# The start of a fused attention and feed-forward kernel: first weight loads ungated, x loads and two statistics moved

**Trace summary.** One profiled execution on the slowest core, in us unless ns is written; L12 is line 12 of the kernel. 1 busy time (PEld: TensorE's weight loads), 2 busy tenths in 40 slices (PEclk: granted clock), 3 DMA queues, 4 the chain that ended last, 5 costly groups with the idle time before them and its releaser, 6 DMA issues.

```text
span 1459.3 us, 20429 instructions; the slowest of 8 cores (1455.5 to 1459.3 us)
## 1 busy us (share of the span) xinstructions
PE 1412.3 (97%) x7274; PEld 670.7 (46%) x7274; DVE 647.6 (44%) x1168; ACT 394.0 (27%) x659; POOL 33.3 (2%) x47
## 2 busy tenths in 40 slices
PE   4899999999999999999999999999999999999997
PEld 2345545554554455444444444444444444444443
DVE  2164554555454345245246246246245245245245
ACT  2234334333433333312302301301301301301310
POOL 2000000000000010000000000000000000000000
PEclk9999999999999999999999999999999999999998
DMA  8994443434333535513012012012012102102102
GB/s 144 196 209 111 112 110 90 108 76 113 87 80 66 123 92 189 181 66 105 5 65 95 15 62 89 23 56 85 34 43 95 36 31 107 37 23 87 37 16 86
DMA packets 51137, 123.58 MB, mean 85 GB/s; under 512 B 3680, under 2 KB 18144, under 8 KB 50016
## 3 DMA queue, kind: packets, MB, share of 16 engines
q1 hardware_dynamic: 32944, 84.54, 17.1%
q0 software_dynamic: 18096, 37.75, 14.6%
HBM read 113.89 MB, written 46.14 MB: 110 GB/s over the span
## 4 chain that ended last, share of the span: by engine, by line
PE 93%; DMA 4%; DVE 1%; issue 1%; POOL 0%; ACT 0%; SPq 0%; DVEq 0%; ACTq 0%; POOLq 0%
PE pD L287 30%; PE pO L391 15%; PE pS L391 15%; PE pD L269 13%; PE pD L278 8%; PE pD L296 8%; DMA wq<-w_qkv 3%; PE pS L323 1%; PE pS L320 1%; PE pT L334 1%; PE pO L345 1%; PE pT L308 1%; DMA xs<-x 1%; POOL wq L784 0%; DVE acc L671 0%
## 5 line engine op out<-in xcount | busy, mean ns | idle before, releaser
L414 ACT ACTIVATE hrl<-pD 128x512 bf16<-128x512 f32 x256 | 153.1, 598 | 348.8 <-PE pD L287 340.9
L612 DVE TENSOR_TENSOR hsb<-hrl 128x512 bf16<-128x512 bf16 x256 | 108.3, 425 | 297.1 <-ACT hrl L414 297.0
L269 PE MATMUL pD<-xnT,wq 128*128 128x512 bf16 x1024 | 228.6, 382 | 4.6 <-DMA wq<-w_qkv 3.3
L287 PE MATMUL pD<-xnc,fcA 128*128 128x512 bf16 x1024 | 223.1, 379 | 0.0
L287 PE MATMUL pD<-xnc,fcB 128*128 128x512 bf16 x1024 | 222.3, 379 | 0.0
L269 PEld LDWEIGHTS pD<-xnT,wq 128*128 128x128 bf16 x1024 | 100.6, 98 | 127.8 <-issue 10.3
L287 PEld LDWEIGHTS pD<-xnc,fcB 128*128 128x128 bf16 x1024 | 100.0, 98 | 121.0
L287 PEld LDWEIGHTS pD<-xnc,fcA 128*128 128x128 bf16 x1024 | 100.1, 98 | 119.5
L278 PE MATMUL pD<-wq,xnT 128*128 128x512 bf16 x528 | 122.5, 386 | 7.0 <-DMA wq<-w_qkv 7.0
L496 ACT ACTIVATE gsb<-acc 128x1024 bf16<-128x1024 bf16 x32 | 33.8, 1056 | 336.6 <-DVE acc L671 336.5
L605 DVE SCALAR_TENSOR_TENSOR stt<-bo,pD 128x512 bf16<-128x512 f32 x60 | 41.2, 687 | 169.2 <-PE pD L296 169.2
(11 more groups left out here) (63 smaller groups left out, 872.8 us busy)
## 6 DMA issues: line engine op xcount, KB each, us to landing
xi<-x SPq DMA_DIRECT2D x32, 512.0 KB, 4.5
out<-xi SPq DMA_DIRECT2D x32, 512.0 KB, 3.0
xt<-x SPq DMA_DIRECT2D x24, 512.0 KB, 3.7
xn_sc<-xnT SPq DMA_DIRECT2D x8, 1024.0 KB, 6.3
st_sc<-stt SPq DMA_DIRECT2D x32, 256.0 KB, 2.5
wpr_sc<-w_projT POOLq DMA_DIRECT2D x16, 512.0 KB, 5.9
xnc<-xn_sc SPq DMA_DIRECT2D x8, 1024.0 KB, 7.1
sti<-st_sc SPq DMA_DIRECT2D x32, 256.0 KB, 4.7
```

What stands on the lines that cost most here:

```text
L269: mm = E.matmul(bank[:], A["wq"][:, base: base + 128], xnT[:, kc, c0: c0 + 512], start=(kc == 0), stop=(kc == 7))
L287: mm = E.matmul(bank[:], A["fcA" if part < 16 else "fcB"][:, w0: w0 + 128], A["xnc"][:, x0: x0 + 512], start=(kc == 0), stop=(kc == 7))
L414: E.activation(dst, pD[n % 3][:], AF.Relu if kind == "fc" else AF.Copy).then_inc(a_d, 1)
L612: E.tensor_tensor(A["hsb"][:, c0: c0 + 512], hr, hr, ALU.mult).then_inc(v_h, 1)
```

**Starting point.**

- measured time, median: 1460.74 us
- the profiled execution: 1460.96 us, span 1459.3 us on its slowest core (1455.5 on its fastest)
- TensorE busy: 1412.3 us, 97%
- VectorE, ScalarE busy: 647.6 us (44%), 394.0 us (27%)
- chain that ended last: TensorE 93%, DMA 4%
- 0 to 13 us: TensorE idle
- 13 to 25 us: TensorE busy 4.05 us
- 25 to 56 us: TensorE busy 30.55 us, granted clock 1.00
- 56 to 65 us: TensorE busy 2.03 us, granted clock 0.82
- 95 to 110 us: TensorE busy 13.75 us, granted clock 0.89

**Reference program.**

```python
xn = layernorm(x)                                   # over 1024 channels, eps 1e-5
# attention in windows of 4 rows, stride 2, 8 heads
qkv = xn @ w_qkv                                    # 1024 x 3072
win = qkv[:, idx]; q, k, v = split(win, 3)
attn = softmax(einsum('bnqhd,bnkhd->bnhqk', q, k) / 32)
y = (attn @ v) @ w_out + b_out
s = zeros.at[:, idx].add(y)                         # overlap-add
# feed-forward with spikes
h = square(relu(xn @ W_fc.T)); y = h @ W_proj.T     # 1024 -> 4096 -> 1024
mem = 0; 5 times: mem = 0.9 * mem + y - (mem > 1); spk = mem > 1
g = silu(sum(spk) / 5)
out = x + s * g
```

**Patch.** GpSimd's first weight piece no longer waits for x tile 2; w_out, issued behind the six pieces, now waits for x tile 8. SyncE waits for piece 2 (was 3) before x tiles 4 and 5, and for piece 3 (was 4) before tiles 6 and 7. VectorE takes the statistics of tile 8, normalises it, and takes the statistics of tile 9 ahead of step 0, not behind its softmax; the statistics of tile 10 and the normalising of tile 9 stay in step 0. ScalarE's reciprocal deviations follow.

```diff
@@ scalar_engine
                 rstd(4 + (n - 15) // 2)
+        rstd(8)
         for i in range(NA):
...
             if i not in EARLY:
                 evacuate(BEFORE[i][0])
+                if i == 0:
+                    rstd(9)
                 exps(i)
             for n, g in enumerate(BEFORE[i][0 if i in EARLY else 1:]):
-                if n == 1 and 0 < i and i + 10 < NT:
+                if n == 1 and i + 10 < NT:
                     rstd(i + 10)
                 evacuate(g)
-            if i == 0:
-                rstd(8)
             take_weights(i)
-            if i == 0:
-                rstd(9)
-                rstd(10)
@@ vector_engine
         take_xn(7)
+        statistics(8)
+        normalise(8)
+        statistics(9)
         E.wait_ge(d_c, 32)
         for i in range(NA):
             compact(i)
...
             spread(i)
-            if i == 0:
-                statistics(8)
-                normalise(8)
-                statistics(9)
-                normalise(9)
-                statistics(10)
...
-            if 1 <= i and i + 10 < NT:
+            if i + 10 < NT:
                 statistics(i + 10)
-            if 1 <= i and i + 9 < NT:
+            if i + 9 < NT:
                 normalise(i + 9)
@@ sync_engine
         for t in range(4, 8):
             if t % 2 == 0:
-                E.wait_ge(d_w[3 + (t - 4) // 2], 16)
+                E.wait_ge(d_w[2 + (t - 4) // 2], 16)
             load_x(t)
@@ gpsimd_engine
-        E.wait_ge(d_x0[2], 16)
         for n in range(6):
             E.dma_start(wq3[:, :, 512 * n: 512 * (n + 1)], src[:, :, 512 * n: 512 * (n + 1)]).then_inc(d_w[n], 16)
+        E.wait_ge(d_x[0], 16)
         E.dma_start(A["wo"][:].rearrange("p (k c) -> p k c", k=8),
                     wout_d.rearrange("(k p) c -> p k c", p=128)).then_inc(d_wo, 16)
```

**Forecast.** The prediction took TensorE, 97% busy, as the bound, with the change acting on its idle stretches at the start. It summed 7 us there and 1 in steps 0 and 1 to 8 to 9 us, so 1452 us, range 1447 to 1457.5.

**After the run.** Change in run time: -0.21%.

The changed kernel takes 1457.7 us (median of 17 runs) against 1460.74 before, a ratio of 0.9979 with a 95% interval of 0.9971 to 0.9988: about 3 us faster, where 8 to 9 were forecast, and just above the forecast range of 1447 to 1457.5.

A forecast was written before the change was run, and what follows sets the result against it.

The forecast's parts named there:

- 7 us for the earlier weights: Start of the kernel: second v group 4 to 6 us earlier, plus 1.7 for the clock, together 7 us.
- 1 us for steps 0 and 1: Steps 0 and 1: 2.5 us from shorter waits, against about 1.3 of TensorE idle behind ScalarE; net 1 us.
- TensorE waits for the weights at the start, and the gain is there: Start, before step 0: TensorE's idle stretches, such as 7.0 us for piece 5, shrink as weights start some 11 us earlier.
- The shared start delays x tile 3 by 5 to 8 us, so that q/k starts at 26 to 28: First loads: weights share the DMA engines with x tiles 0 to 3; first dense group starts at 26 to 28 us.
- Piece 5 lands near 57 us, and the second v group finds it there: Last weight piece, at 6.3 us per piece and 2 per x tile; second v group starts at 58.5 to 60.5.
- No wait, so 1.7 us from the clock: Second v group: without a wait its eight products take the usual 1.89 us, not 3.57 at the lower clock.
- In steps 0 and 1 the change gains 2.5 us and costs 1.3, net plus 1: Waits of 1.97 and 1.25 us shrink or go; compact(0), about 4.7 us later, costs TensorE about 1.3 through ScalarE.

**Why the prediction was wrong.**

The main cause of the outcome: the change puts ScalarE's reciprocal deviation of tile 10 between two copy-outs of step 0, and the statistics that it needs come late. ScalarE waits for it, and TensorE behind it, and that costs 5 to 6 us. With this one operation left behind the copy-outs, the rest of the change took 1453.0 to 1454.2 us against 1461.0 to 1463.9, 8.7 us less on average (one run of 1477.4 us of the kernel before left out). With the whole change the kernel took 1457.7 against 1460.74, 3.0 us less, and in a second measurement 3.4 us less. With nothing but the wait of the first weight piece removed from the kernel before, it took 1455.6 to 1457.0 us against 1460.5 to 1462.6, some 5 us less: that is nearly all that the loads bring.

The forecast of 1452 us was added up from 7 us for the earlier weights and 1 us for steps 0 and 1 (its sum says 8 to 9, its terms give 8). That the kernel without the blocked copy-outs comes to the 8 to 9 us is luck. Between the slowest cores its first scores come 80.41 - 75.15 = 5.3 us earlier, and steps 0 and 1 are 2.7 us shorter: 5.3 and 2.7, and not 7 and 1.

- "TensorE waits for the weights at the start, and the gain is there": right. The wait for piece 5 fell from 6.97 us to 3.45 between the slowest cores, with the q/k groups starting 1.45 us earlier too. Of the 7 us forecast, 5.2 are seen at the first scores of the core that is last there, and 6.5 at those of the core with the longest span.
- "The shared start delays x tile 3 by 5 to 8 us, so that q/k starts at 26 to 28": wrong. VectorE took tile 3 up at 16.82 us on the slowest core, and at 16.2 to 17.1 on all eight. Before it had been 15.78 on the slowest core, whose first tile came late, and 13.7 to 14.5 on the other seven. The delay is thus 2 to 3 us on seven cores and 1 us between the slowest. TensorE started at 23.4 to 24.3 us on all cores, where it had been 21.4 to 25.5. In the kernel before, tiles 2 and 3 were paced by VectorE's own work, one in 2.2 us, with the data there on all cores but one. The slower loads ate that reserve: on the slowest core VectorE now waited 0.81 us for tile 2 and 0.24 for tile 3.
- "Piece 5 lands near 57 us, and the second v group finds it there": off by 1.6 us, and with it the order of events. q/k ended sooner than forecast and the piece came later (58.64 us). What limits it now is the DMA engines' work itself: their share is 1.14 between 13 and 25 us, against 0.78 before. The piece came 6.0 us earlier, although the first piece is issued 11.4 us earlier: by 25 us 1.0 MB more had been moved, which is 5.4 us at the 186 GB/s of both kernels from there on. The Trainium skill, "DMA: Bandwidth & Descriptors", section "Issuing engines are not separate DMA queues", says that transfers started by different engines run on the same 16 DMA engines and interleave; the trace agrees, since the share with both queues at work was 1.01 (5 to 13 us), no higher than the 1.15 that the weights alone had taken it to, and the x tiles came later.
- "No wait, so 1.7 us from the clock": mostly wrong. With 3.45 us of waiting left, the eight products took 3.26 us, not 1.89. Only three of eight cores, with waits of 1.4 to 2.5 us, ran them in 1.89; a fourth with 2.42 us took 2.84. From the start of this group to the first scores the three took 13.87 us and the slowest core 15.24, where the slowest core before had taken 15.76: 0.5 us came back and not 1.7.
- "In steps 0 and 1 the change gains 2.5 us and costs 1.3, net plus 1": this is the step that failed most. The gains are real: without the blocked copies, the two steps (from the first product of step 0's scores to that of step 2's) take 29.34 us, against 32.07 in the kernel before: 2.7 us less, with a bank wait of 0.87 us already in it. The waits that went were longer than the one core read for the forecast showed. Its q/k group waited 1.25 us at the lower clock; on the two cores of the kernel before that kept the full clock the same group waited 2.65, and the two steps took 32.1 us there too. TensorE waited for ScalarE there in either case, and the lower clock cost the kernel before nothing in these steps. The cost side is where the forecast failed. It saw only the bank wait of 0.87 us (as 1.3), the one behind tile 9's deviation and the exponential. It had no term for what the edit `if n == 1 and i + 10 < NT` also does: it puts tile 10's deviation between copy-outs of step 0. Its statistics stand behind the softmax that the change itself had made 4.5 us later (5.6 us after scores(0) and not 1.1). ScalarE waited 3.72 us for them with three copy-outs behind, and TensorE 2.91 us. That alone is 32.41 - 29.34 = 3.1 us at full clock. With only the new order and the old loads, the same waits stood on all eight cores.
- What no term held: on three of eight cores the granted clock fell behind these two bank waits, to 0.81 between 90 and 105 us on the slowest, and the two steps grew from 32.4 to 35.0 us. This time no slack took it up. The program ends with its slowest core, so this counts in full. The sum closes there: between the slowest cores of the two profiles, the first scores come 80.41 - 73.88 = 6.5 us earlier, 35.0 - 32.1 = 2.9 us are given back, and the span is 1459.3 - 1455.7 = 3.6 us shorter.

**What to carry to other kernels.**

An engine that copies out PSUM banks holds TensorE by its program order: before a small operation is put between two copy-outs, look where its operand is produced, and whether the same change has made that later. A condition such as `0 < i` in the first step may be what keeps a pipeline apart while it fills. Freeing an early load gained only what it moved while the DMA engines had stood idle: here 1.0 MB, or 5.4 us at the rate of the loads behind it, for an issue 11.4 us earlier. It also pays to read more than the slowest core before forecasting: here its first x tile came later than on the others, and its lower clock hid 1.4 us of a wait.

**What the hardware showed that was not expected.**

- The granted clock is decided core by core. With the same program and the same two bank waits (0.87 and 2.9 us, with eight products between them), it fell in step 0 on three of eight cores in one execution and on four in another, and on none in the one profiled execution in which the same waits came with the old loads. In two others of that kernel, cores of 1464.3 and 1464.6 us had a mean granted clock of 0.990, where the kernel before, measured beside it, had no core below 0.992 but in its run of 1477.4 us. It seems to fall there too, but no trace shows it. With the 2.9 us wait removed it stayed at 1.00 on all eight in these steps, and the slowest core of five executions took 1451.3 to 1452.5 us, where that of the changed kernel took 1455.0 to 1457.9. The two levels are 1.2 and 2.4 GHz: eight products of 512 columns take 1.89 us at the upper one, and 3.57 where they ran wholly at the lower one. The Trainium skill, "TensorE: Matmul & The Clock Gate", section "A second HAM failure mode: psum-queue depth-cycling", tells of a kernel whose short idles between product groups, from cycling through PSUM banks, brought the lower clock back; the runs here agree on the cores that were hit, with 2.6 us as the price on the slowest. Why one core is hit and the next is not stays open.
- What a lower clock costs depends on what stands behind it. In the kernel before it fell on six of eight cores in step 1 (0.89 between 95 and 110 us on the slowest), and steps 0 and 1 took 32.1 us on all eight, since TensorE then waited 1.25 us for ScalarE and not 2.65. In the changed kernel that slack is gone, and the same kind of fall cost 2.6 us.
- Four x tiles loaded beside the first weights came only 2 to 3 us later on seven of eight cores: VectorE took tile 3 up at 16.2 to 17.1 us, 13.7 to 14.5 before.
